# A graph attention layer on eight cores: x scores moved from VectorE to GpSimd and ScalarE, and four adjacency loads moved to ScalarE's queue

## The chip, the cores and the metric

The kernel runs on the eight cores of one Trainium2 chip. Each core has TensorE (PE in the profile, with its weight loads as PEld), VectorE (DVE), ScalarE (ACT), GpSimd (POOL) and SyncE (SP). They run their own instruction streams and meet at semaphores. Transfers are issued by an engine on a queue and are carried out by 16 DMA engines of the core. The cores exchange nothing: each makes 1024 of the 8192 output rows.

The metric is the device time of the slowest core, in microseconds. The kernel before took 143.77 us, the median of three runs (143.3 to 143.93).

## The reference, cut to what matters

```python
def _L0_gnn_ref(h, adj, W_w, a1, a2, gamma, beta):      # h is x: 8192 x 128, adj: 8192 x 8192
    Wh = h @ W_w.T
    si = Wh @ a1
    sj = Wh @ a2
    e = si[:, None] + sj[None, :]
    e = jnp.where(e >= 0, e, 0.2 * e)
    alpha = jax.nn.softmax(jnp.where(adj == 0, -1e9, e), axis=1)
    agg = alpha @ Wh
    elu = jnp.where(agg > 0, agg, jnp.expm1(agg))
    return _layer_norm(h + elu, gamma, beta)
```

(The case of rows without any neighbour is left out here.) Two scores per node are needed: `si`, of the core's own 1024 rows, and `sj`, of all 8192 nodes. The kernel never forms `Wh` for the scores: it forms `v1 = a1 W` and `v2 = a2 W`, and a score is the product of a row of x with such a vector, summed over 128 columns.

## The kernel before, in words

**Tiles.** The 8192 nodes are 64 tiles of 128. For each tile t a core loads 128 x 1024 integers of its transposed adjacency (`adj_sb`, 512 KB, 20 buffers). VectorE turns them into weights in one instruction of 1024 columns (`weights`, L633), and TensorE multiplies these into eight accumulators with the tile's 128 rows of x, which ScalarE has scaled beforehand (`scale_tile`, L485). A 129th column of x gives the softmax denominator.

**Stages.** The tiles are cut into four stages: 0 to 11, 12 to 23, 24 to 39, 40 to 63. Each stage uses as its reference the maximum of all scores up to its end, so before a stage starts, all x rows of that stage have to be loaded and scored. x comes in 16 groups of four tiles (258 KB each). The first three groups are loaded ahead of all and scored ahead of tile 0. The other 13 stand in the order of loads and of VectorE's work where the table `X_AT` puts them: the group is loaded before tile t+1 and scored on VectorE before that tile (L581: four instructions, each followed by one that reads the accumulator). The table `MAX_AT` puts the maximum of stages 1, 2 and 3 before tiles 7, 19 and 35 (`part_max`, L589). These are the tiles right after the last group of the stage, groups 5, 9 and 15. TensorE then turns the 128 partial maxima into a row (`column_max`, L314), ahead of its own products of the same tile. VectorE's `whole_max`, `gaps` and `rises` follow some tiles later, and ScalarE makes exponentials from them. At a stage's start ScalarE also rescales the eight accumulators (L479).

**Orders.** Every engine works in the order in which its code is written. SyncE issues all loads, in the order of `loads_of`: `aw_sb` (a1, a2 and W), x groups 0 to 2, `wgb_sb` (the tail), adjacency tile 0, and so on. From tile 20 on a load first waits until VectorE has used the buffer. The last 12 tiles come in two pieces. GpSimd sets constants, scales the first tile, and at the end takes four small powers.

**Start.** TensorE forms v1 and v2 as soon as `aw_sb` is there, with dummy products around that. VectorE scores the core's own rows and groups 0 to 2, the maximum goes through TensorE and back, and then the weights of tile 0 are made.

Of the kernel before, what the change touches and what calls it, by code (L numbers as in the profile page):

```python
# [9 lines left out]
ALU = mybir.AluOpType  # L10
# [4 lines left out]
P = 128  # L15
N = 8192
D = 128
# [10 lines left out]

BUFS = 20
SLOTS = 12  # L30
ENDS = 12
# [6 lines left out]
XB = 4  # L38
# [44 lines left out]
def gat_kernel(nc, x_flat, adj_flat, a_and_w, w_t_and_rows, out):  # L83

    ctx = ExitStack()
    with ctx:
# [73 lines left out]
        si_kept = sem("si_kept")  # L160
        scored = sem("scored")
        top_part = sem("top_part")
        max_done = sem("max_done")
# [35 lines left out]
        out_ready = sem("out_ready")  # L199
        out_stored = sem("out_stored")  # L200

        def flat(t):
# [32 lines left out]
        def _(sp):  # L235
# [5 lines left out]

            pieces = pieces_of()

            def piece(load):
                first, t, c0, c1 = pieces[load]
                return adj_flat[first:first + P * (c1 - c0)].rearrange("(p c) -> p c", p=P)

            def load_adj(t):
                if t >= BUFS:

                    sp.wait_ge(e_ready, t - BUFS + 1)
                sp.dma_start(adj_sb[:, t % BUFS, :], piece(f"a{t}")).then_inc(adj_loaded[t % BUFS], 16)  # L252

# [181 lines left out]
        def _(act):  # L435
# [32 lines left out]
            def rescale(s):  # L468
# [4 lines left out]
                for k in range(len(PARTS)):  # L473
# [4 lines left out]
                    for b in range(*PARTS[k]):  # L478
                        nc.scalar.activation(acc_of(b), acc_of(b), ACT.Copy,  # L479
                                             scale=shrink[:, s, b:b + 1]).then_inc(rescaled, 1)  # L480

            def scale_tile(t):

                act.wait_ge(q_joined, 1 if t < OWN else 2 + stage_of(t))
                nc.scalar.activation(table_of(t)[:, 0:D], x_sb[:, t, 0:D], ACT.Copy,  # L485
                                     scale=q_cols[:, t:t + 1]).then_inc(scaled, 1)
# [23 lines left out]
            def positive(k):  # L510
                b0, b1 = PARTS[k]
                for b in range(b0, b1):
                    nc.scalar.activation(agg[:, b, :], blocks_of(k, proj_ps[k])[:, b - b0, :], ACT.Relu,  # L513
                                         scale=rden[:, b:b + 1]).then_inc(pos_ready, 1)

            act.wait_ge(v_done, 1)
            nc.scalar.copy(v2_row, v2_ps).then_inc(v_ready, 1)
# [8 lines left out]
            keep(1)  # L526
            for t in range(1, STAGES[0][1]):
                scale_tile(t)
            act.wait_ge(rows_wide, 1)
            nc.scalar.copy(wide_sb[:, :, :].rearrange("p n k -> p (n k)"), wide_ps).then_inc(rows_ready, 1)  # L530
            act.wait_ge(rows_ready, 1)
            for s in range(1, len(STAGES)):
# [8 lines left out]
                for t in range(t0 + AHEAD, t1):  # L541
                    scale_tile(t)

            take_sums(0)
# [17 lines left out]
        def _(dve):  # L562
# [10 lines left out]
            def score(n):  # L573

                dve.wait_ge(x_loaded[n], 16)
                if n >= 2:

                    dve.wait_ge(scored, n - 1)
                for k in range(XB):
                    t = n * XB + k  # L580
                    ins = nc.vector.tensor_tensor_reduce(junk[:, n % 2, k, :], x_sb[:, t, 0:D], v2_row, 1.0,  # L581
                                                         0.0, ALU.mult, ALU.add, s_cols[:, t:t + 1])
                ins.then_inc(scored, 1)

            def part_max(s):
                t1 = STAGES[s][1]

                dve.wait_ge(scored, t1 // XB)
                nc.vector.reduce_max(top[:, 2 * s:2 * s + 1], s_cols[:, 0:t1], AX_X).then_inc(top_part, 1)  # L589
# [145 lines left out]
            for t in range(1, NT - ENDS):  # L735
                if t - 1 in X_AT:
                    score(X_AT[t - 1])
# [54 lines left out]
        def _(pool):  # L792
            def deviation(k):
# [4 lines left out]
                                        ALU.pow).then_inc(rstd_ready, 1)  # L798

            nc.gpsimd.memset(ident[:, :], 0.0).then_inc(consts_ready, 1)  # L800
            pool.wait_ge(consts_ready, 1)
# [7 lines left out]
            nc.gpsimd.tensor_scalar(own_scaled[:, 0, 0:D], x_sb[:, 0, 0:D], q_cols[:, 0:1], None,  # L809
                                    ALU.mult).then_inc(first_scaled, 1)  # L810
            for k in range(len(PARTS)):
                deviation(k)
# [45 lines left out]
```

## Time and profile before

| | before |
|---|---|
| time, median of 3 runs | 143.77 us |
| the profiled execution, its own time | 144.54 us |
| its span on the slowest core, first to last instruction | 141.8 us |
| spans of the eight cores | 140.3 to 141.8 us |
| PE / DVE / ACT / POOL busy | 92% / 82% / 30% / 3% |
| DMA, mean over the span | 273 GB/s |

The page is that of one execution on the slowest core. Busy shares are means over a start of about 12 us, the loop over tiles up to about 134 us, and an end of about 8 us; what binds in each is read from the chain and the waits, not from the shares. A DMA's time to landing counts from its issue, and so holds its time in the queue.

### The profile page before, as it was taken

The numbers are of one execution on the slowest core, as the hardware profiler recorded it, in microseconds if no ns is written. First come the engines' busy times: TensorE is split into PE (matmuls) and PEld (weight loads), VectorE is DVE, ScalarE is ACT, GpSimd is POOL, SyncE is SP. The second block draws the span as 40 slices with busy tenths as digits, with TensorE's granted clock in tenths as the row PEclk, the third lists the DMA queues.
The fourth block names the chain that finished last, engine by engine and source line by source line (L and its number), as shares of the span: only waits on it lengthen the run. The fifth ranks groups of instructions, "written<-read, shape, count | busy, mean of one in ns | idle before, by whom it ended". The sixth has DMA issues, their size and how long they took to land.

```text
span 141.7 us, 2935 instructions; the slowest of 8 cores (140.3 to 141.8 us)
## 1 busy us (share of the span) xinstructions
PE 130.4 (92%) x1091; PEld 123.9 (87%) x1091; DVE 116.8 (82%) x304; ACT 42.8 (30%) x141; POOL 4.6 (3%) x13
## 2 busy tenths in 40 slices
PE   4978999999989899999999899999999999999930
PEld 2746899999989899999998899999999999999910
DVE  0599989899789699878888998778788797968983
ACT  3119500038800026870000026992000000164430
POOL 3001000000000000000000000000000000002121
PEclk9999999999999999999999999999999999999998
DMA  4899999999999999999999999999999999300111
GB/s 105 178 320 307 346 329 329 334 348 313 309 365 305 311 282 313 344 350 323 316 346 329 330 340 291 319 315 302 346 344 276 338 345 295 114 0 0 56 37 56
DMA packets 14637, 38.62 MB, mean 273 GB/s; under 512 B 1568, under 2 KB 4384, under 8 KB 14624
## 3 DMA queue, kind: packets, MB, share of 16 engines
q1 hardware_dynamic: 14624, 38.45, 85.1%
q8 instruction: 8, 0.13, 0.3%
q14 instruction: 5, 0.04, 0.1%
HBM read 37.91 MB, written 0.52 MB: 271 GB/s over the span
## 4 chain that ended last, share of the span: by engine, by line
DMA 39%; PE 38%; SPq 14%; DVE 5%; issue 1%; ACT 1%; DVEq 0%
DMA adj_sb<-adj_flat 39%; PE acc L308 36%; SPq L252 8%; SPq L239 5%; DVE wgt L633 2%; DVE work L702 1%; DVE stats L685 1%; DVE agg L677 1%; DVE work L712 0%; PE p_two L385 0%; ACT work L507 0%; ACT agg L513 0%; PE p_one L385 0%; PE acc L385 0%; SPq L262 0%
## 5 line engine op out<-in xcount | busy, mean ns | idle before, releaser
L308 PE MATMUL acc<-x_sb,wgt 128*128 128x129 f32 x896 | 103.7, 276 | 1.9 <-DVE wgt L633 1.8
L308 PEld LDWEIGHTS acc<-x_sb,wgt 128*128 128x128 f32 x896 | 101.4, 192 | 3.7 <-DVE wgt L633 3.2
L633 DVE SCALAR_TENSOR_TENSOR wgt<-p_one,g_cols,adj_sb 128x1024 f32<-128x1024 f32 (+2 forms) x48 | 47.1, 1014 | 8.4 <-DMA adj_sb<-adj_flat 7.3
L633 DVE SCALAR_TENSOR_TENSOR wgt<-p_two,g_cols,adj_sb 128x1024 f32<-128x1024 f32 (+1 forms) x29 | 35.9, 1245 | 5.1 <-DMA adj_sb<-adj_flat 4.7
L485 ACT ACTIVATE x_sb<-x_sb,q_cols 128x128 f32<-128x128 f32 x56 | 17.2, 420 | 0.1
L308 PEld LDWEIGHTS acc<-own_scaled,wgt 128*128 128x128 f32 x128 | 14.7, 192 | 1.5 <-POOL own_scaled L809 0.9
L308 PE MATMUL acc<-own_scaled,wgt 128*128 128x129 f32 x128 | 15.4, 279 | 0.6 <-ACT x_sb L465 0.5
L581 DVE CUSTOM_DVE_ANT_0 junk<-x_sb,work 128x128 f32<-128x128 f32 x64 | 14.6, 287 | 0.9 <-DMA x_sb<-x_flat 0.8
L451 ACT ACTIVATE g_cols<-gap 128x12 f32<-128x12 f32 (+2 forms) x4 | 0.8, 212 | 43.5 <-DVE gap L602 43.5
L492 ACT COPY sums<-acc 128x258 f32<-128x258 f32 (+2 forms) x4 | 1.5, 375 | 29.4 <-PE acc L308 29.4
L296 PE MATMUL acc<-zeros 128*128 128x387 bf16 x21 | 6.2, 437 | 1.9 <-POOL zeros L805 1.9
L479 ACT ACTIVATE acc<-acc,shrink 128x129 f32<-128x129 f32 x24 | 6.5, 359 | 2.6 <-PE acc L308 2.6
L797 POOL TENSOR_TENSOR rstd<-var_eps,minus_half 128x2 f32<-128x2 f32 (+2 forms) x4 | 2.9, 733 | 123.8 <-DVE var_eps L696 123.8
L296 PEld LDWEIGHTS acc<-zeros 128*128 128x128 bf16 x21 | 2.6, 129 | 3.6 <-POOL zeros L805 1.9
L581 DVE DVE_READ_ACCUMULATOR2_ANT s_cols<- 128x1 f32 x64 | 5.3, 83 | 0.0
L568 DVE CUSTOM_DVE_ANT_0 junk<-x_sb,p_two 128x128 f32<-128x128 f32 x4 | 0.9, 285 | 5.3 <-PE p_two L393 5.3
L444 ACT ACTIVATE p_two<-agg 128x512 f32<-128x512 f32 x4 | 2.4, 600 | 4.8 <-DVE agg L616 4.8
L444 ACT ACTIVATE p_one<-agg 128x512 f32<-128x512 f32 x4 | 2.4, 602 | 4.4 <-DVE agg L616 4.4
L616 DVE TENSOR_SCALAR agg<-si_sb,top 128x512 f32<-128x512 f32 x7 | 3.4, 479 | 0.0
L668 DVE SCALAR_TENSOR_TENSOR work<-work,x_sb 128x256 f32<-128x256 f32 (+2 forms) x4 | 1.7, 424 | 1.2 <-ACT work L507 1.2
L702 DVE SCALAR_TENSOR_TENSOR work<-agg,mean_var,wide_sb 128x128 f32<-128x128 f32 x8 | 2.4, 342 | 0.0
L712 DVE SCALAR_TENSOR_TENSOR work<-work,rstd,wide_sb 128x128 f32<-128x128 f32 x8 | 2.4, 348 | 0.0
(68 smaller groups left out, 46.0 us busy)
## 6 DMA issues: line engine op xcount, KB each, us to landing
adj_sb<-adj_flat SPq DMA_DIRECT2D x52, 512.0 KB, 17.5
x_sb<-x_flat SPq DMA_DIRECT2D x16, 258.0 KB, 16.8
adj_sb<-adj_flat SPq DMA_DIRECT2D x12, 320.0 KB, 15.5
adj_sb<-adj_flat SPq DMA_DIRECT2D x12, 192.0 KB, 11.1
out<-work SPq DMA_DIRECT2D x2, 128.0 KB, 1.9
out<-work SPq DMA_DIRECT2D x1, 192.0 KB, 2.1
aw_sb<-a_and_w SPq DMA_DIRECT2D x1, 65.0 KB, 1.9
wgb_sb<-w_t_and_rows SPq DMA_DIRECT2D x1, 65.0 KB, 5.8
```

The source lines that it names most:

```text
L239: sp.dma_start(x_sb[:, first:first + count, :].rearrange("p b k -> p (b k)"), rows).then_inc(x_loaded[n], 16)
L252: sp.dma_start(adj_sb[:, t % BUFS, :], piece(f"a{t}")).then_inc(adj_loaded[t % BUFS], 16)
L296: nc.tensor.matmul(acc[:, n % BANKS, 0:3 * DB], zeros[:, 0:P], zeros[:, :], start=True, stop=True, skip_group_check=True)
L308: return nc.tensor.matmul(acc_of(b), wgt[:, t % SLOTS, b * P:(b + 1) * P], table_of(t), start=False, stop=t == NT - 1, skip_group_check=True)
L444: nc.scalar.activation((p_two, p_one)[s % 2][:, halves(h)], rise[:, halves(h)], ACT.Exp, scale=SLOPE - 1.0).then_inc(p_ready, 1)
L479: nc.scalar.activation(acc_of(b), acc_of(b), ACT.Copy, scale=shrink[:, s, b:b + 1]).then_inc(rescaled, 1)
L485: nc.scalar.activation(table_of(t)[:, 0:D], x_sb[:, t, 0:D], ACT.Copy, scale=q_cols[:, t:t + 1]).then_inc(scaled, 1)
L581: ins = nc.vector.tensor_tensor_reduce(junk[:, n % 2, k, :], x_sb[:, t, 0:D], v2_row, 1.0, 0.0, ALU.mult, ALU.add, s_cols[:, t:t + 1])
L616: nc.vector.tensor_scalar(rise[:, halves(h)], si, top_of(s), 0.0, ALU.add, ALU.max).then_inc(rise_ready, 1)
L633: return nc.vector.scalar_tensor_tensor(out=wgt[:, t % SLOTS, part], in0=(p_two, p_one)[s % 2][:, part], scalar=g_cols[:, t:t + 1], in1=ad ...
L702: nc.vector.scalar_tensor_tensor(out=work[:, b, :], in0=agg[:, b, :], scalar=mean_var[:, b, 0:1], in1=gamma_sb[:, :], op0=ALU.subtract, op ...
L797: nc.gpsimd.tensor_tensor(rstd[:, b0:b1], var_eps[:, b0:b1], minus_half[:, b0:b1], ALU.pow).then_inc(rstd_ready, 1)
```

## The change

Three things change. The 13 groups of x from the fourth on (`POOL_GROUPS`, groups 3 to 15) are no longer scored on VectorE. GpSimd multiplies a whole group (512 columns) with v2 in one instruction into one of two buffers, and ScalarE sums each of the four pieces with an activation that has an accumulator. ScalarE does that at fixed places of its order: group 3 after scaling tile 7, groups 4 and 5 after tile 11, groups 6 to 9 in one block after the last scaling of stage 1, and groups 10 to 15 in one block after the last scaling of stage 2. `part_max` on VectorE waits for these sums.

And the loads of adjacency tiles 0 to 3 are issued by ScalarE, as its first instructions; SyncE leaves them out.

```diff
+POOL_GROUPS = range(3, 16)
+FIRST_LOADS = 4
...
             def load_adj(t):
+                if t < FIRST_LOADS:
+                    return
                 if t >= BUFS:
...
+            def sum_products(n):
+                place = POOL_GROUPS.index(n)
+
+                act.wait_ge(multiplied, place + 1)
+                for k in range(XB):
+                    t = n * XB + k
+                    product = junk[:, 2 + place % 2, k, :]
+                    ins = nc.scalar.activation(product, product, ACT.Copy, accum_out=s_cols[:, t:t + 1])
+                ins.then_inc(summed, 1)
...
+            for t in range(FIRST_LOADS):
+                act.dma_start(adj_sb[:, t, :], piece(f"a{t}")).then_inc(adj_loaded[t], 16)
             act.wait_ge(v_done, 1)
...
-            for t in range(1, STAGES[0][1]):
+            for t in range(1, OWN):
                 scale_tile(t)
+            sum_products(3)
+            for t in range(OWN, STAGES[0][1]):
+                scale_tile(t)
+            sum_products(4)
+            sum_products(5)
...
                 for t in range(t0 + AHEAD, t1):
                     scale_tile(t)
+                if s + 1 < len(STAGES):
+                    for n in range(t1 // XB, STAGES[s + 1][1] // XB):
+                        sum_products(n)
...
             def part_max(s):
                 t1 = STAGES[s][1]
-
-                dve.wait_ge(scored, t1 // XB)
+                by_pool = len([n for n in POOL_GROUPS if n < t1 // XB])
+
+                dve.wait_ge(scored, t1 // XB - by_pool)
+                if by_pool:
+                    dve.wait_ge(summed, by_pool)
...
-                if t - 1 in X_AT:
+                if X_AT.get(t - 1, POOL_GROUPS[0]) not in POOL_GROUPS:
                     score(X_AT[t - 1])
...
+            def products(n):
+                place = POOL_GROUPS.index(n)
+
+                pool.wait_ge(x_loaded[n], 16)
+                if place >= 2:
+
+                    pool.wait_ge(summed, place - 1)
+                nc.gpsimd.tensor_tensor(junk[:, 2 + place % 2, :, :], x_sb[:, n * XB:(n + 1) * XB, 0:D],
+                                        v2_row.unsqueeze(1).broadcast_to([P, XB, D]),
+                                        ALU.mult).then_inc(multiplied, 1)
...
+            pool.wait_ge(si_scored, 2)
+            pool.wait_ge(v_ready, 1)
+            for n in POOL_GROUPS:
+                products(n)
             for k in range(len(PARTS)):
                 deviation(k)
```

VectorE before the change, around tile 35 (its weights wait for `adj_loaded15`), with what each row waits for:

```order
L633 SCALAR_TENSOR_TENSOR wgt<-p_two,g_cols,adj_sb 128x1024 [waits adj_loaded14,used]
L581 ISA junk,s_cols<-x_sb,work 128x128 [waits scored,x_loaded15]
L581 ISA s_cols 128x1
...
L589 TENSOR_REDUCE top<-s_cols 128x1 [waits scored]
L633 SCALAR_TENSOR_TENSOR wgt<-p_two,g_cols,adj_sb 128x1024 [waits adj_loaded15,used]
```

VectorE with the change, at the same place:

```order
L663 SCALAR_TENSOR_TENSOR wgt<-p_two,g_cols,adj_sb 128x1024 [waits adj_loaded14,used]
L619 TENSOR_REDUCE top<-s_cols 128x1 [waits summed,scored]
L663 SCALAR_TENSOR_TENSOR wgt<-p_two,g_cols,adj_sb 128x1024 [waits adj_loaded15,used]
```

The eight rows of group 15's scores are gone from VectorE, and the maximum ahead of tile 35 waits for ScalarE's sums.

ScalarE before the change, from the scaling of stage 1 (after the rescaling of the accumulators) to that of stage 2:

```order
L479 ACTIVATE acc<-acc,shrink 128x129 x8
L485 ACTIVATE x_sb<-x_sb,q_cols 128x128 x8
L451 ACTIVATE g_cols<-gap 128x16
L453 ACTIVATE q_cols<-gap 128x16
L444 ACTIVATE p_two<-agg 128x512 x2
L465 COPY x_sb<-q_cols 128x16
```

ScalarE with the change, at the same place:

```order
L485 ACTIVATE acc<-acc,shrink 128x129 x8
L501 ACTIVATE x_sb<-x_sb,q_cols 128x128 x8
L495 ACTIVATE junk,s_cols<-junk 128x128 x16
L457 ACTIVATE g_cols<-gap 128x16
L459 ACTIVATE q_cols<-gap 128x16
L450 ACTIVATE p_two<-agg 128x512 x2
L471 COPY x_sb<-q_cols 128x16
```

The 16 sums of groups 6 to 9 stand in one block behind the scaling of tile 23, which itself stands behind the rescaling.

SyncE's queue at the start, before the change (`aw_sb`, x groups 0 to 2, the tail, then adjacency tiles and x groups):

```order
L271 DMA aw_sb<-a_and_w 128x130
L239 DMA x_sb<-x_flat 128x516 x3
L262 DMA wgb_sb<-w_t_and_rows 128x130
L252 DMA adj_sb<-adj_flat 128x1024 x2
L239 DMA x_sb<-x_flat 128x516
```

SyncE's queue at the start with the change:

```order
L277 DMA aw_sb<-a_and_w 128x130
L249 DMA x_sb<-x_flat 128x516 x3
L268 DMA wgb_sb<-w_t_and_rows 128x130
L249 DMA x_sb<-x_flat 128x516 x2
L258 DMA adj_sb<-adj_flat 128x1024 x3
```

ScalarE's first rows with the change:

```order
L440 UNCONDITIONAL_BRANCH
L533 DMA adj_sb<-adj_flat 128x1024 x4
L535 ACT_TABLE_LOAD
L535 COPY work<-p_two 128x128
```

Adjacency tiles 0 to 3 leave SyncE's queue for the head of ScalarE's, so that groups 3 and 4 of x follow directly behind the tail.

## Rows read from the trace of the kernel before

**Rows 1.** The chain that ended last, in order of time: start us, us, what

```profile
58.44 16.82 DMA adj_sb<-adj_flat
...
75.35 1.29 DVE wgt L633
...
76.69 3.84 PE acc L308 x32
80.53 0.11 PE p_one L314
80.64 43.10 PE acc L308 x384
```

**Rows 2.** Stretches of core 5: busy by engine (x instructions), PEclk, DMA share, GB/s

```profile
0.00:3.50 3.50, 1.57 (x5) 0.74 (x6) 0.00 (x0) 1.28 (x1) 1.10 (x8) 1.00 0.43 100
3.50:7.00 3.50, 3.50 (x17) 2.40 (x16) 1.73 (x17) 0.60 (x3) 0.00 (x0) 1.00 0.95 186
14.00:76.00 62.00, 60.77 (x517) 58.38 (x516) 53.76 (x147) 18.46 (x64) 0.00 (x0) 1.00 0.99 327
```

**Rows 3.** Waits from 12.3 to 81 us: us in total, times, longest

```profile
DVE wgt L633 <- DMA adj_sb<-adj_flat: 7.2, 11, 1.8
PEld acc L308 <- DVE wgt L633: 3.9, 10, 1.0
```

**Rows 4.** Timeline 14 to 17 us, TensorE at tiles 1 and 2: start us, us [idle before]

```profile
14.43 1.86 PEld L308 LDWEIGHTS acc<-own_scaled,wgt 128*128 128x128 f32 x16 [0.29 <-DVE wgt L633]
16.47 3.65 PEld L308 LDWEIGHTS acc<-own_scaled,wgt 128*128 128x128 f32 x32 [0.18 <-DVE wgt L633]
```

**Rows 5.** SyncE's queue, timeline around 60 us: the load of x group 15

```profile
60.36 1.44 SPq L239 DMA_DIRECT2D x_sb<-x_flat  x1
```

**Rows 6.** The tile x_sb, window on that load alone: its issue to landing

```profile
DMA to landing us min/median/max: 16.8/16.8/16.8
```

**Rows 7.** Timeline around tiles 33 to 35: start us, us, engine, line, operation, tiles [idle before]

```profile
75.35 2.56 DVE L633 SCALAR_TENSOR_TENSOR wgt<-p_two,g_cols,adj_sb 128x1024 f32<-128x1024 f32 x2 [0.73 <-DMA adj_sb<-adj_flat]
76.69 3.65 PEld L308 LDWEIGHTS acc<-x_sb,wgt 128*128 128x128 f32 x32 [1.00 <-DVE wgt L633]
77.82 0.28 DVE L581 CUSTOM_DVE_ANT_0 junk<-x_sb,work 128x128 f32<-128x128 f32 x1
78.03 0.29 DVE L581 CUSTOM_DVE_ANT_0 junk<-x_sb,work 128x128 f32<-128x128 f32 x1
...
78.78 0.22 DVE L589 TENSOR_REDUCE top<-s_cols 128x1 f32<-128x64 f32 x1
78.92 2.47 DVE L633 SCALAR_TENSOR_TENSOR wgt<-p_two,g_cols,adj_sb 128x1024 f32<-128x1024 f32 x2
80.25 0.14 PEld L314 LDWEIGHTS p_one<-ident,top 128*128 128x128 f32 x1
80.37 2.76 PEld L308 LDWEIGHTS acc<-x_sb,wgt 128*128 128x128 f32 x24
```

**Rows 8.** Groups by line and shape: busy us, mean ns of one | idle before

```profile
L633 DVE SCALAR_TENSOR_TENSOR wgt<-p_two,g_cols,adj_sb 128x1024 f32<-128x1024 f32 x27 | 34.3, 1281 | 5.8 <-DMA adj_sb<-adj_flat 5.0 <-PE acc L308 0.5
L485 ACT ACTIVATE x_sb<-x_sb,q_cols 128x128 f32<-128x128 f32 x56 | 17.2, 420 | 0.1
L581 DVE DVE_READ_ACCUMULATOR2_ANT s_cols<- 128x1 f32 x64 | 5.3, 83 | 0.0
L809 POOL TENSOR_SCALAR own_scaled<-x_sb,q_cols 128x128 f32<-128x128 f32 x1 | 0.6, 610 | 9.7 <-ACT q_cols L453 9.7
```

**Rows 9.** ScalarE's timeline, scaling of tiles 16 to 23 behind the rescaling

```profile
35.17 2.16 ACT L479 ACTIVATE acc<-acc,shrink 128x129 f32<-128x129 f32 x8 [1.23 <-PE acc L308]
37.19 2.48 ACT L485 ACTIVATE x_sb<-x_sb,q_cols 128x128 f32<-128x128 f32 x8
```

**Rows 10.** DMA, window 0 to 3.5 us in 40 slices: busy tenths

```profile
DMA  0000000000000000000166653596808599999559
```

**Rows 11.** SyncE's queue at the start, timeline: aw, x groups 0 to 2, tail, adjacency

```profile
0.73 0.38 SPq L271 DMA_DIRECT2D aw_sb<-a_and_w  x1
1.16 1.36 SPq L239 DMA_DIRECT2D x_sb<-x_flat  x3
2.56 0.43 SPq L262 DMA_DIRECT2D wgb_sb<-w_t_and_rows  x1
3.04 0.90 SPq L252 DMA_DIRECT2D adj_sb<-adj_flat  x2
```

**Rows 12.** ScalarE's timeline, 0 to 6 us

```profile
0.72 1.28 ACT L517 ACT_TABLE_LOAD   x1 [0.72 <-PEq L833]
5.27 0.27 ACT L517 COPY work<-p_two 128x128 f32<-128x128 f32 x1 [3.26 <-PE p_two L393]
```

**Rows 13.** The tile x_sb, window on the load of x group 2: issue, landing

```profile
L239 SPq DMA_DIRECT2D x_sb<-x_flat x1: 429/429/429, 2.1 to 2.1; - x1
...
DMA to landing us min/median/max: 5.5/5.5/5.5
```

**Rows 14.** Timeline 7.7 to 13 us: score of group 2, TensorE's tile 0

```profile
7.81 0.29 DVE L581 CUSTOM_DVE_ANT_0 junk<-x_sb,work 128x128 f32<-128x128 f32 x1
...
12.28 1.86 PEld L308 LDWEIGHTS acc<-own_scaled,wgt 128*128 128x128 f32 x16 [0.92 <-POOL own_scaled L809]
```

More of the change, by code:

```diff
@@ L161, in gat_kernel @@
         scored = sem("scored")
+        multiplied = sem("multiplied")
+        summed = sem("summed")
         top_part = sem("top_part")
@@ L200, in gat_kernel, with piece @@
         out_stored = sem("out_stored")
+        pieces = pieces_of()
+        def piece(load):
+            first, t, c0, c1 = pieces[load]
+            return adj_flat[first:first + P * (c1 - c0)].rearrange("(p c) -> p c", p=P)
         def flat(t):
@@ L240, in load_x @@
                     x_loaded[n], 16)
[L242 to L246, printed above, removed]
             def load_adj(t):
+                if t < FIRST_LOADS:
+                    return
                 if t >= BUFS:
@@ L575, in score @@
                 dve.wait_ge(x_loaded[n], 16)
-                if n >= 2:
-                    dve.wait_ge(scored, n - 1)
+                place = len([m for m in range(n) if m not in POOL_GROUPS])
+                if place >= 2:
+                    dve.wait_ge(scored, place - 1)
                 for k in range(XB):
                     t = n * XB + k
-                    ins = nc.vector.tensor_tensor_reduce(junk[:, n % 2, k, :], x_sb[:, t, 0:D], v2_row, 1.0,
+                    ins = nc.vector.tensor_tensor_reduce(junk[:, place % 2, k, :], x_sb[:, t, 0:D], v2_row, 1.0,
                                                          0.0, ALU.mult, ALU.add, s_cols[:, t:t + 1])
@@ L798, in deviation @@
                                         ALU.pow).then_inc(rstd_ready, 1)
+            def products(n):
+                place = POOL_GROUPS.index(n)
+                pool.wait_ge(x_loaded[n], 16)
+                if place >= 2:
+                    pool.wait_ge(summed, place - 1)
+                nc.gpsimd.tensor_tensor(junk[:, 2 + place % 2, :, :], x_sb[:, n * XB:(n + 1) * XB, 0:D],
+                                        v2_row.unsqueeze(1).broadcast_to([P, XB, D]),
+                                        ALU.mult).then_inc(multiplied, 1)
             nc.gpsimd.memset(ident[:, :], 0.0).then_inc(consts_ready, 1)
```

## The prediction

> **What bounds the kernel now.** I read the chain that ended last first. Up to 75 us it is a sequence of adjacency transfers; from 76.7 us on it is TensorE's products without a break [rows 1]. So the loop has two parts. In the first, the loads set the pace: from 14 to 76 us the DMA engines are busy for 0.99 of the time and move 327 GB/s [rows 2]. This is the stretch in which the 16 x groups travel beside the adjacency. In the second, no x is left to load and TensorE is the slower one. The end is therefore fixed by when TensorE gets past tiles 33 to 35, near 76 to 80 us; what follows takes the same time in both kernels, unless VectorE falls behind.
>
> Second, the waits from 12.3 to 81 us: VectorE waits 7.2 us for adjacency tiles, TensorE 3.9 us in ten pieces for VectorE [rows 3]. That is all that TensorE can lose at its start without being late at tile 35, less 0.29 and 0.18 us that stand at tiles 1 and 2 and remain [rows 4]: about 3.4 us.
>
> Third, the timeline at tile 35, on which the change acts. Group 15 is issued at 60.36 us and lands 16.8 us later, at 77.2 us [rows 5, 6]. VectorE is then on tile 34, scores from 77.82, makes the maximum at 78.78 and the weights of tile 35 at 78.92; TensorE starts tile 35 at 80.37 us, right behind tile 34 [rows 7]. From landing to TensorE's tile 35 that is 3.2 us.
>
> **VectorE's relief.** 52 scores leave it. They follow each other every 0.21 us [rows 7], so 10.9 us. I count this as nothing: it lies in the stretch where VectorE waits 7.2 us for adjacency [rows 3], and freeing buffers sooner does not speed up DMA engines that are busy all the time [rows 2]. After 81 us VectorE has no scores in either kernel.
>
> **The new chain at tile 35.** In place of VectorE's 0.85 us, a group now takes landing, GpSimd's product, four sums on ScalarE, the maximum, and only then the weights of tile 35, since VectorE's maximum stands ahead of them in its order.
> - GpSimd's product of 512 columns is not in this trace. Below, VectorE's four scores, 4 x 0.21 = 0.85 us [rows 7]; above, four times GpSimd's 0.61 us for 128 columns [rows 8], 2.44. I take 1.7, the middle.
> - ScalarE's four sums: below, its pace in scaling, where eight take 2.48 us and one 0.42, so (2.48 - 0.42)/7 = 0.29 each after the first, 3 x 0.29 + 0.42 = 1.3 us [rows 8, 9]; above, four that do not overlap, each with an accumulator read as on VectorE, 4 x (0.42 + 0.083) = 2.0 [rows 8]. I take 1.6.
> - Hand-overs: TensorE starts 0.05 us after the weights of tile 33 (75.35 + 1.28 against 76.69) [rows 7, 8]. To GpSimd, to ScalarE and to VectorE I take 0.1 each: 0.35 in all.
> - Maximum to weights 0.14 us [rows 7], weights 1.28 us [rows 8].
>
> The sum is 1.7 + 1.6 + 0.35 + 0.14 + 1.28 = 5.1 us (3.9 to 6.2) against 3.2: tile 35 is late by 1.9 us (0.7 to 3.0), if group 15 lands as before.
>
> GPSIMD Engine Reference of the Trainium skill, section Elementwise — side-by-side cycle accounting, has a two-input product of 2048 float columns at 4497 ns; scaled to 512 that is an estimate of 1.1 us, the chain would be 4.5 us, and the forecast 0.6 us lower. No row here shows such an instruction.
>
> At tiles 7 and 19 the same chain stands behind groups 5 and 9, but lateness there is made up while TensorE still waits for loads. At tile 19 ScalarE also has 16 sums behind the scaling that ended at 37.19 + 2.48 = 39.7 us [rows 9]; four groups of 1.6 take 6.4. That hides behind seven tiles of TensorE.
>
> **What the early loads give.** The DMA engines idle until 1.66 us (19 of 40 slices of 3.5 us) [rows 10] and then are not at pace: 100 GB/s in the first 3.5 us, 186 in the next [rows 2]. At 327 GB/s from 1.66 to 7 us they would have moved 1.75 MB; they moved 1.0. The missing 0.75 MB are 2.3 us, the upper bound. The lower comes from busy shares: idle 3.5 x 0.57 - 1.66 = 0.33 us, and 3.5 x 0.05 = 0.18, together 0.5 us [rows 2]. From 3.5 to 7 us the engines are 0.95 busy with slow packets, which more queued work need not cure. I take 1.4 us, the middle. All loads are then earlier by this, group 15 and tile 33 among them. ScalarE's four issues take about 0.43 us each (SyncE's pace in [rows 11]) and stand ahead of its table load; its first copy starts only at 5.27 us [rows 12], which hides them: 0.72 + 4 x 0.43 + 1.28 = 3.7 us.
>
> So on this core tile 35 moves by 1.9 - 1.4 = +0.5 us.
>
> **What the early loads cost.** ScalarE's 2 MB now compete with `aw_sb` and x groups 0 to 2, on which the start hangs. Group 2 is issued at 2.1 and lands 5.5 us later, at 7.6 [rows 13]; its score starts at 7.81, and TensorE's tile 0 follows at 12.28 [rows 14]. Bounds for its landing: 7.6 if SyncE's queue is not disturbed. If both queues share evenly, it lands when `aw_sb`, three groups and four tiles, (65 + 3 x 258 + 4 x 512) KB = 2.96 MB, have passed: at 327 GB/s from 1.66 us that is 10.7; at the old pace to 7 us (1.0 MB) and 327 GB/s after, 13.0. I take 10.9. TensorE then starts 3.3 us late and has 3.4 us to lose: this path ends 0.1 us earlier than before, just under the first, and no dearer than nothing so long as group 2 lands by 11.
>
> DMA: Bandwidth & Descriptors of the Trainium skill, section Queues, rings and completion order, says that each DMA engine takes packets in turn from the queues that have work. By that rule group 2 would wait for about as many adjacency packets as it and what is ahead of it have themselves, which is the even sharing; the trace has one queue of loads and can't show it.
>
> **Sum.** The profiled execution takes 144.54 us (141.8 us of span and 2.7 around it), 0.77 above the median of 143.77. On it: 144.54 + 0.5 = 145.0; two paths within 0.6 us of each other on eight cores, of which the slowest counts, add an estimated 0.1 to 0.2. That is +0.6 on the median: 144.4 us.
>
> **The rivals.**
> A, the start decides. Group 2 lands at up to 13.0 us, TensorE starts 5.4 us late against 3.4 to lose: +2.0, so 145.8 us. For it: x packets are slow at the start even alone. Against it: the 327 GB/s reached later. It decides from a landing of about 11.5 us on.
> B, the sums decide. Product and sums near the upper ends and loads only 0.9 us earlier: 6.0 - 3.2 - 0.9 = +1.9, 145.7 us; with 2.0 us per group ScalarE's block at tile 19 would be late as well. Against it: both engines idle otherwise.
> C, the loads win, on the other side. Loads 2.3 us earlier, the chain 4.3 us, group 2 not after 9.7: 4.3 - 3.2 - 2.3 = -1.2, 142.6 us. For it: the engines had 0.57 idle at the start. Against it: group 2 must hardly be held up by the tiles that make the loads early.
>
> **How the numbers follow.** A measurement here tells 0.5% (0.72 us) from no change. The forecast, a shift between -0.3 and +1.4 us (143.5 to 145.2) set by group 15's chain, has 0.42: 0.02 of it faster, 0.32 the same, 0.08 slower. A has 0.22 (0.05 the same, 0.17 slower), B 0.18 (0.02, 0.16), C 0.18 (0.15 faster, 0.03 the same). Together: faster 0.17, same 0.42, slower 0.41. The range is 143.0 to 146.0: C reaches below it, and the ends of A and B above it, with 0.1 each.
>
> **What would show it.** Right: VectorE idle ahead of the maximum at tile 35, released by ScalarE; TensorE waiting there for VectorE, and hardly between tiles 1 and 30; the first products at about 15.5 us; over 250 GB/s from 3.5 to 7 us; a product of about 1.7 us and about 0.4 us for a sum. Wrong: first products before 14 us (then C), or after 16.5 (then A); sums that take over 0.5 us each (then B); the weights slower than 1.28 us while GpSimd multiplies, for which I counted nothing.

## The result and the profile after

The changed kernel takes 147.88 us (median of 6, 147.09 to 148.51) against 143.85 us for the kernel before on the same chip (median of 6): a ratio of 1.0279, 95% interval 1.0239 to 1.0319. Ratios, here and below, compare executions in the faster of the two states in which a program on eight cores runs, so that they can differ a little from the quotient of the medians. The changed kernel is slower, and the prediction (144.4 us, range 143.0 to 146.0) was wrong. What happened is the mechanism of rival A, the start decides, at about twice its price.

The profiled execution takes 147.66 us, with a span of 145.3 us on the slowest core, core 1. The other cores span 142.7 to 145.3. First the chain that ended last on core 1: start us, us, what.

```profile
2.09 13.01 DMA x_sb<-x_flat
...
20.52 12.51 PE acc L314 x112
...
40.36 14.78 PE acc L314 x128
...
55.25 28.81 PE acc L314 x256
...
84.17 43.10 PE acc L314 x384
```

Before, this chain was adjacency transfers up to 75 us [rows 1]. Now it is one transfer, x group 2, issued at 2.09 us and landing at 15.10, and from 20.5 us on TensorE's products, broken only where a stage ends. The last long piece, 384 products, takes 43.10 us in both kernels and starts at 84.17 us in place of 80.64 [rows 1]. These 3.53 us are the difference of the spans (145.3 against 141.8), so all of the loss arises ahead of tile 35, and nothing after it matters.

It can be followed on these two cores step by step. Group 2 lands at 15.10 us in place of 7.6 [rows 13], 7.5 later. TensorE's tile 0 starts at 20.16 in place of 12.28 [rows 14], 7.9 later. From there to the last long piece TensorE takes 64.0 us in place of 68.4, so it makes up 4.35. 3.6 of these are waits for VectorE, which were 3.9 us [rows 3] and are 0.3 now; the rest was not followed. 7.9 - 4.35 = 3.5 us. The 0.3 us, over the whole span, are the last figure of this row (line, engine, operation, tiles, count, busy us, mean ns, then the idle time before it and what ended most of it):

```profile
L314 PEld LDWEIGHTS acc<-x_sb,wgt 128*128 128x128 f32 x896 | 101.1, 192 | 0.7 <-DVE wgt L663 0.3
```

All eight cores show the same. What follows is worked out from each core's own trace; us, sorted by the landing of group 2; the last column is what the core's DMA engines had moved by 7 us.

| core | group 2 lands | TensorE starts tile 0 | span | MB by 7 us |
|---|---|---|---|---|
| 0 | 12.7 | 17.8 | 142.7 | 1.35 |
| 5 | 12.9 | 17.8 | 142.8 | 1.39 |
| 6 | 12.9 | 18.0 | 144.3 | 1.42 |
| 2 | 13.2 | 18.3 | 143.7 | 1.41 |
| 4 | 13.5 | 18.6 | 143.4 | 1.05 |
| 3 | 14.7 | 19.8 | 144.8 | 1.06 |
| 1 | 15.1 | 20.2 | 145.3 | 1.09 |
| 7 | 15.4 | 20.4 | 145.3 | 1.12 |

Core 7 gets group 2 2.6 us later than core 0 and also ends 2.6 us later; cores 6 and 2 end later than their landing says, for a reason that comes below (the clock). The last column parts the cores into two halves: of two neighbours (0 and 1, 2 and 3, 4 and 5, 6 and 7) one has moved 1.35 MB or more by 7 us, the other 1.12 or less, and the second is the one that gets group 2 later. The same holds for every pair in the traces of e1, e3, e6, e7, e9 and e10, which all have loads on ScalarE's queue at the start; before, all eight cores have 0.95 to 1.03 MB. It is not always the same core of a pair, and why one falls behind no run here shows.

From landing to tile 0 is 4.9 to 5.1 us on every core, and was 4.5 to 4.8 before. The difference is TensorE's clock. TensorE's products for the column maximum and behind it, dummy products among them, stand between the two. Here is the first of them on core 1 of the changed kernel, on its core 2, and on core 5 before (start us, us, engine, line, operation, tiles, idle before):

```profile
16.32 0.47 PE L320 MATMUL p_two<-ident,top 128*128 128x128 f32 x1 [2.41 <-DVE top L619]
14.46 0.47 PE L320 MATMUL p_two<-ident,top 128*128 128x128 f32 x1 [3.44 <-DVE top L619]
8.99 0.32 PE L314 MATMUL p_two<-ident,top 128*128 128x128 f32 x1 [1.12 <-DVE top L589]
```

On core 2 the granted clock is 0.50 at this time, that is 1.2 GHz in place of 2.4 (its rows stand further below, where the missing term is told), and the product on core 1 is as slow. In e7, with 22 more dummy products, this product takes 0.32 us on all eight cores, and from landing to tile 0 is 4.5 us on all of them.

Now why group 2 is so late. Stretches of core 1: length, busy time by engine (x instructions; PE, PEld, DVE, ACT, POOL), PEclk, DMA share, GB/s. The 1.00 under PEclk is no reading here: the trace has no record of this core's clock ahead of 20.2 us (18.0 on core 0, of which a row follows later).

```profile
0.00:3.50 3.50, 1.57 (x5) 0.73 (x6) 0.00 (x0) 0.05 (x1) 1.10 (x8) 1.00 0.29 68
3.50:7.00 3.50, 1.32 (x5) 0.60 (x4) 0.00 (x0) 1.23 (x1) 0.00 (x0) 1.00 0.98 244
7.00:10.50 3.50, 2.06 (x8) 0.96 (x7) 0.62 (x5) 0.27 (x1) 0.00 (x0) 1.00 0.97 298
10.50:14.00 3.50, 3.05 (x10) 1.59 (x10) 2.09 (x20) 0.85 (x2) 0.00 (x0) 1.00 0.95 280
```

The kernel before, core 5, from 7 us on:

```profile
7.00:10.50 3.50, 2.14 (x15) 1.16 (x13) 3.43 (x30) 0.52 (x1) 0.00 (x0) 1.00 1.04 316
10.50:14.00 3.50, 2.97 (x24) 2.30 (x23) 3.27 (x6) 3.37 (x12) 0.61 (x1) 1.00 0.95 298
```

Summed over four stretches of 3.5 us, core 1 of the changed kernel has moved 3.5 x (68 + 244 + 298 + 280) kB = 3.12 MB by 14 us; core 5 of the kernel before, with 100 and 186 in the first two [rows 2], 3.15 MB. On the core that sets the time the early loads moved no byte more: they moved other bytes first. (Over all eight cores it is 222 to 244 GB/s from 0 to 14 us, against 224 to 229 before; the 239 to 244 are those of cores 0, 2, 5 and 6, which get group 2 first.) Which bytes, the DMA queues of core 0 show for the time up to 12.73 us, when its group 2 lands (q10 is ScalarE's queue, q1 SyncE's: packets, MB, share of 16 engines):

```profile
q10 hardware_dynamic: 570, 2.09, 50.5%
q1 hardware_dynamic: 702, 0.97, 30.7%
```

By then all but 0.01 of ScalarE's 2.10 MB had set out. The even sharing that the prediction named as its upper case is what takes place, and the 3.06 MB in all are close to its 2.96.

### The profile page after: what moved, and what is told of

It is laid out like the page before. It is cut to its first block, busy times and chain, and to the rows that moved or that the text cites. A ratio compares the mean times of both kernels' runs of the same rounds, so it can differ in the third digit from the quotient of the medians.

```text
span 145.3 us, 2950 instructions; the slowest of 8 cores (142.7 to 145.3 us)
## 1 busy us (share of the span) xinstructions
PE 131.0 (90%) x1091; PEld 124.2 (85%) x1091; DVE 106.6 (73%) x200; ACT 58.5 (40%) x245; POOL 19.9 (14%) x26
## 4 chain that ended last, share of the span: by engine, by line
PE 78%; DMA 9%; DVE 8%; issue 1%; SPq 1%; ACT 1%; DVEq 0%
PE acc L314 73%; DMA x_sb<-x_flat 9%; DVE wgt L663 3%; DVE agg L646 1%; PE acc L302 1%; PE acc L296 1%; DVE junk L608 1%; PE p_one L309 1%; DVE work L732 1%; SPq L249 1%; DVE stats L715 1%; DVE agg L707 1%; DVE work L742 0%; PE p_two L391 0%; ACT work L523 0%
## 5 line engine op out<-in xcount | busy, mean ns | idle before, releaser
L314 PE MATMUL acc<-x_sb,wgt 128*128 128x129 f32 x896 | 102.4, 275 | 0.1
L663 DVE SCALAR_TENSOR_TENSOR wgt<-p_one,g_cols,adj_sb 128x1024 f32<-128x1024 f32 (+2 forms) x48 | 45.9, 1012 | 2.7 <-DMA adj_sb<-adj_flat 2.6
L663 DVE SCALAR_TENSOR_TENSOR wgt<-p_two,g_cols,adj_sb 128x1024 f32<-128x1024 f32 (+1 forms) x29 | 35.0, 1240 | 2.0 <-DMA adj_sb<-adj_flat 1.8
L837 POOL TENSOR_TENSOR junk<-x_sb,work 128x512 f32<-128x512 f32 x13 | 15.3, 1185 | 42.2 <-DMA x_sb<-x_flat 22.5
L495 ACT ACTIVATE junk<-junk 128x128 f32<-128x128 f32 x52 | 15.3, 303 | 2.4 <-POOL junk L837 2.4
L314 PE MATMUL acc<-own_scaled,wgt 128*128 128x129 f32 x128 | 14.6, 275 | 0.0
L495 ACT ACTIVATION_READ_ACCUMULATOR junk<-junk 128x1 f32 x52 | 10.1, 195 | 0.0
L302 PE MATMUL acc<-zeros 128*128 128x387 bf16 x21 | 7.8, 528 | 1.9 <-POOL zeros L846 1.9
L646 DVE TENSOR_SCALAR agg<-si_sb,top 128x512 f32<-128x512 f32 x7 | 4.7, 666 | 0.0
L608 DVE CUSTOM_DVE_ANT_0 junk<-x_sb,work 128x128 f32<-128x128 f32 x12 | 2.8, 289 | 2.5 <-DMA x_sb<-x_flat 2.5
## 6 DMA issues: line engine op xcount, KB each, us to landing
x_sb<-x_flat SPq DMA_DIRECT2D x16, 258.0 KB, 15.9
adj_sb<-adj_flat SPq DMA_DIRECT2D x12, 192.0 KB, 10.9
```

Source lines behind the costliest of these rows:

```text
L302: nc.tensor.matmul(acc[:, n % BANKS, 0:3 * DB], zeros[:, 0:P], zeros[:, :], start=True, stop=True, skip_group_check=True)
L314: return nc.tensor.matmul(acc_of(b), wgt[:, t % SLOTS, b * P:(b + 1) * P], table_of(t), start=False, stop=t == NT - 1, skip_group_check=True)
L495: ins = nc.scalar.activation(product, product, ACT.Copy, accum_out=s_cols[:, t:t + 1])
L608: ins = nc.vector.tensor_tensor_reduce(junk[:, place % 2, k, :], x_sb[:, t, 0:D], v2_row, 1.0, 0.0, ALU.mult, ALU.add, s_cols[:, t:t + 1])
L646: nc.vector.tensor_scalar(rise[:, halves(h)], si, top_of(s), 0.0, ALU.add, ALU.max).then_inc(rise_ready, 1)
L663: return nc.vector.scalar_tensor_tensor(out=wgt[:, t % SLOTS, part], in0=(p_two, p_one)[s % 2][:, part], scalar=g_cols[:, t:t + 1], in1=ad ...
```

## The experiments

Each kernel is the kernel before or the changed one with a small edit. The kernel before measured 144.65 us beside e1 to e4, 144.6 beside e5 to e8, and 144.73 beside e9 to e11. Ratios are to it.

**e1: the early loads alone.** The scores go back to VectorE; ScalarE still issues four adjacency tiles at the start.

```diff
-POOL_GROUPS = range(3, 16)
+POOL_GROUPS = range(3, 3)
...
-            sum_products(3)
...
-                if X_AT.get(t - 1, POOL_GROUPS[0]) not in POOL_GROUPS:
+                if t - 1 in X_AT:
```

> The four adjacency loads stay on ScalarE's queue, all scores go back to VectorE. Theory 1 (the start decides: x groups 0 to 2 share the DMA engines with the four tiles, TensorE starts 6 to 8 us late and then runs without a break): group 2 lands at 12.5 to 15.5 us and the time is that of the changed kernel, 147 to 148.3 us. Theory 2 (the way of the scores over GpSimd and ScalarE decides): not above 145 us.

Measured: 147.95 us, 1.0231 (1.0187 to 1.0276). Group 2 lands at 12.8 to 15.3 us, TensorE starts at 17.9 to 20.4. Its chain has the same two pieces as that of the changed kernel:

```profile
2.09 13.23 DMA x_sb<-x_flat
...
84.29 43.11 PE acc L314 x384
```

So the early loads by themselves make the loss.

**e2: the scores alone.** GpSimd and ScalarE make the scores; all loads are SyncE's again.

```diff
-FIRST_LOADS = 4
+FIRST_LOADS = 0
```

> The scores stay on GpSimd and ScalarE, SyncE issues all loads again. Theory 1: TensorE starts at 12.3 to 13 us as before; the chain at tile 35 is, with the product of 1.19 us and the sums of 4 x 0.5 us seen in the changed kernel, 1.19 + 2.0 + 0.35 + 0.14 + 1.28 = 5.0 us against 3.2, so 1.7 us later: 145.5 us, with TensorE waiting for VectorE at tile 35. Theory 2: 147 us or more.

Measured: 145.58 us, 1.0051 (1.0022 to 1.0080). TensorE starts at 12.3 to 12.8 us as before, and reaches tile 35 at 80.4 to 81.5 in place of 78.7 to 80.4. Timeline of core 0 at tile 35 (start us, us, engine, line, operation, tiles, idle before):

```profile
77.38 1.18 POOL L837 TENSOR_TENSOR junk<-x_sb,work 128x512 f32<-128x512 f32 x1 [2.79 <-DMA x_sb<-x_flat]
78.60 0.31 ACT L495 ACTIVATE junk<-junk 128x128 f32<-128x128 f32 x1 [2.70 <-POOL junk L837]
...
79.97 0.22 DVE L619 TENSOR_REDUCE top<-s_cols 128x1 f32<-128x64 f32 x1 [1.94 <-ACT junk L495]
80.11 2.46 DVE L663 SCALAR_TENSOR_TENSOR wgt<-p_two,g_cols,adj_sb 128x1024 f32<-128x1024 f32 x2
...
81.44 0.74 PEld L314 LDWEIGHTS acc<-x_sb,wgt 128*128 128x128 f32 x6 [1.06 <-DVE wgt L663]
```

This is the new chain of the prediction, and here TensorE does wait for it, 1.06 us. It measures 81.44 - 77.38 = 4.1 us against 3.2 before [rows 7], so +0.9; the ratio makes it 0.7 us, the medians differ by 0.9.

**e3: one early load in place of four.**

```diff
-FIRST_LOADS = 4
+FIRST_LOADS = 1
```

> As the changed kernel, but ScalarE issues only adjacency tile 0. Theory 1 with a lateness in proportion to the bytes that compete: group 2 lands at about 7.7 + 7.5/4 = 9.6 us, TensorE starts at 14.3, less than the 3.4 us that it can lose, and tile 35's chain sets the end: 145.1 us. If a single competing tile already costs most of it: 147 us. Theory 2: 147 us or more.

Measured: 144.98 us, 1.0026 (0.9995 to 1.0057). Group 2 lands at 8.0 to 9.9 us and TensorE starts at 12.9 to 15.3, all within what it can make up. Group 15 lands at 76.4 to 77.2 us (75.8 to 77.1 before): this load, issued earlier, does not bring the later ones forward.

**e4: four loads on ScalarE's queue, but only once group 2 has landed.**

```diff
-            for t in range(FIRST_LOADS):
-                act.dma_start(adj_sb[:, t, :], piece(f"a{t}")).then_inc(adj_loaded[t], 16)
...
+            act.wait_ge(x_loaded[2], 16)
+            for t in range(FIRST_LOADS):
+                act.dma_start(adj_sb[:, t, :], piece(f"a{t}")).then_inc(adj_loaded[t], 16)
```

> As the changed kernel, but ScalarE issues its four loads only when x group 2 has landed. Theory 1: the start is as before or up to 1.5 us late (tile 0 lands at 12 to 13 us), inside what TensorE can lose; tile 35's chain sets the end: 145 to 145.7 us. Theory 2: 147 us or more.

Measured: 149.55 us, 1.0336 (1.0275 to 1.0396): a miss, and the slowest of all. Group 2 lands at 7.2 to 7.7 us as it should. But now adjacency tile 0, issued on ScalarE's queue at 7.3 to 7.7 us, lands at 15.9 to 17.3 us, while tile 4 of SyncE's queue, which is needed later, is there at 11.7 to 12.7. The sharing is only the second part of this. The first packet of ScalarE's queue sets out at 11.5 to 11.9 us on all eight cores, some 4 us after its issue; until then loads pass that SyncE had issued earlier. The queues of core 1 from 7.7 to 11.8 us (packets, MB, share):

```profile
q1 hardware_dynamic: 407, 1.24, 95.7%
q10 hardware_dynamic: 1, 0.00, 0.6%
```

From 12 to 17 us the two then share, 244 packets against 217. Why ScalarE's queue does not get its turn earlier was not settled. VectorE waits for tile 0 on core 1 (us in total, times, longest):

```profile
DVE wgt L664 <- DMA adj_sb<-adj_flat: 8.2, 3, 6.0
```

TensorE starts at 16.8 to 18.2 us, which by itself would be mostly made up. The rest is TensorE's clock. Stretches of core 1, columns as above (PEclk is the granted clock, 1.00 for 2.4 GHz and 0.50 for 1.2):

```profile
12.00:17.00 5.00, 0.00 (x0) 0.00 (x0) 0.00 (x0) 5.00 (x22) 2.49 (x3) 0.85 1.00 306
17.00:20.00 3.00, 1.77 (x8) 1.80 (x9) 1.93 (x3) 1.33 (x9) 0.00 (x0) 0.50 1.02 355
20.00:23.50 3.50, 3.50 (x23) 3.50 (x22) 2.04 (x2) 1.54 (x9) 1.18 (x1) 0.67 1.00 331
```

TensorE has no product from 12 to 17 us; the clock falls in this stretch, and its first products then run at 0.50 until 22.3 us. Tiles 0 to 6 take 16.1 us on this core, against 12.7 to 12.9 on six cores of the changed kernel: 3.2 to 3.4 us that nothing gives back.

**e5: the longer chain taken out of e2.** Groups 5, 9 and 15, behind which a maximum stands, are scored by VectorE; the other ten stay on GpSimd and ScalarE.

```diff
-POOL_GROUPS = range(3, 16)
-FIRST_LOADS = 4
+POOL_GROUPS = [n for n in range(3, 16) if n not in (5, 9, 15)]
+FIRST_LOADS = 0
...
-            sum_products(5)
...
-                        sum_products(n)
+                        if n in POOL_GROUPS:
+                            sum_products(n)
```

> As the run with the scores moved and all loads on SyncE's queue (0.5% above the kernel before), but groups 5, 9 and 15, on which the maxima wait at once, are scored on VectorE. If the longer chain from a group's landing to the maximum is what cost that 0.5%: the kernel before, a ratio of 0.998 to 1.002, with no wait of the maximum for ScalarE. If GpSimd or ScalarE slow something else (the weights, the rescaling): 1.004 or more. VectorE's ten scores fewer give nothing, since loads bind.

Measured: 144.46 us, 0.9981 (0.9941 to 1.0021). The 0.5% of e2 goes when the longer chain goes. And 40 scores fewer on VectorE gain nothing that can be measured.

**e6: the early tiles in packets of half the size.** ScalarE issues eight loads of 512 columns in place of four of 1024; the bytes are the same.

```diff
-                act.dma_start(adj_sb[:, t, :], piece(f"a{t}")).then_inc(adj_loaded[t], 16)
+                for h in range(2):
+                    act.dma_start(adj_sb[:, t, halves(h)], piece(f"a{t}")[:, halves(h)]).then_inc(adj_loaded[t], 16)
...
```

(VectorE's waits for these tiles, left out here, count both halves.)

> As the changed kernel, but ScalarE issues each of its four tiles as two loads of 512 columns, so that the same 2 MB travel in packets of 2 KB. Sharing packet by packet: while the 32 packets per engine of aw and x groups 0 to 2 pass, 32 half packets pass, 1 MB; group 2 lands at about 2.3 + 11.6 x 1.9/3.0 = 9.7 us, TensorE starts at 14.7, and the ratio to the kernel before is 1.005 to 1.01. Sharing by bytes, or a queue that is served first: group 2 at 13 to 15 us as in the changed kernel and 1.023 to 1.028.

Measured: 146.05 us, 1.0078 (1.0036 to 1.0119). Group 2 lands at 10.1 to 12.5 us, TensorE starts at 14.6 to 17.0. The queues from 4 to 12 us on core 1 (packets, MB, share), first of the changed kernel, then of e6:

```profile
q10 hardware_dynamic: 410, 1.49, 62.4%
q1 hardware_dynamic: 398, 0.73, 33.5%
```

```profile
q10 hardware_dynamic: 647, 1.18, 52.1%
q1 hardware_dynamic: 645, 0.99, 43.5%
```

Two queues that both have work get as many packets each, within 3%, whatever a packet holds. A packet of the profile is here one row of a tile in one partition. In the changed kernel an early packet of ScalarE's carries twice the bytes of one of SyncE's (1.49 MB in 410, against 0.73 in 398), so SyncE's queue gets a third of the bytes; with half packets its part rises from 33% to 46%, and group 2 comes 2.6 to 2.9 us earlier. DMA: Bandwidth & Descriptors of the Trainium skill, section Queues, rings and completion order, has each DMA engine take turns between the queues that have work, a packet at a time, where the page's packet is several descriptors. These traces agree that the queues take turns, 410 against 398 and 647 against 645; how many rows one turn has, they do not show, and e4 shows a queue that waits some 4 us for its first turn.

**e7: 22 more dummy products ahead of the first tile,** so that TensorE is not idle while it waits for group 2.

```diff
-            warm(7)
+            warm(13)
...
-            warm(4)
+            warm(10)
...
-            warm(6)
+            warm(16)
```

> As the changed kernel with 22 more dummy products on TensorE in the three waits of the start, so that its granted clock neither stays at 1.2 GHz nor falls back. If the slow clock at the start is a part of the loss: 0.4 to 0.8 us less than the changed kernel, 1.022 to 1.025. If only the landing of group 2 counts: 1.027 to 1.028.

Measured: 147.03 us, 1.0109 (1.0028 to 1.0189), more gained than expected, but with a wide interval (the medians alone, 147.03 against 144.6, give 1.017), and not measured beside the changed kernel. So both were run again on one chip.

**e9: the changed kernel again. e10: the kernel of e7 again, beside it.**

> The changed kernel itself once more, beside the next run on one chip, so that the two can be set against each other. Both theories: 1.023 to 1.032 times the kernel before (first time 1.0279), x group 2 landing at 12.7 to 15.4 us, TensorE starting its first tile at 17.8 to 20.4.

> The changed kernel with 22 more dummy products ahead of the first tile, again, now beside the changed kernel on one chip. Theory 1 (the late start costs the wait for x group 2, and beside it a clock that is down while TensorE waits): the first seven tiles take 12.9 to 13.2 us in place of 13.2 to 13.9, so 0.3 to 0.9 us below the changed kernel, ratio to before 1.018 to 1.025. Rival (the clock has no share, the earlier 1.0109 was a run with an earlier landing of x group 2): the same time as the changed kernel within 0.3 us. Rival (the clock is most of the loss): 2 us or more below it, 1.012 or less.

Measured: e9 147.52 us, 1.0178 (1.0102 to 1.0253), below the ratio that was expected: its time is 0.4 us shorter than the first time, and the kernel before took 0.9 us longer here. Measured twice, the loss is thus 2.8 and 1.8%. e10 measured 147.22 us, 1.0170 (1.0109 to 1.0231). The two are 0.3 us apart, with overlapping runs (146.88 to 148.96 and 146.98 to 147.40). So the larger gain of e7 does not hold, and dummy products are no cure: what is left of the loss is the wait for group 2, which lands between 12.6 and 15.7 us in both.

**e8: another way to relieve the bound.** The kernel before, with five stages in place of four, so that the x loads are spread to tile 43 and not to tile 35.

```diff
-STAGES = [(0, 12), (12, 24), (24, 40), (40, NT)]
+STAGES = [(0, 12), (12, 24), (24, 36), (36, 48), (48, NT)]
...
-X_AT = {1: 3, 3: 4, 6: 5, 12: 6, 14: 7, 16: 8, 18: 9, 24: 10, 26: 11, 28: 12, 30: 13, 32: 14, 34: 15}
-MAX_AT = {6: 1, 18: 2, 34: 3}
+X_AT = {1: 3, 3: 4, 6: 5, 12: 6, 15: 7, 18: 8, 24: 9, 27: 10, 30: 11, 36: 12, 38: 13, 40: 14, 42: 15}
+MAX_AT = {6: 1, 18: 2, 30: 3, 42: 4}
...
```

> The kernel before (no score moved, no load moved) with five stages, 0-11, 12-23, 24-35, 36-47 and 48-63, and the x groups spread up to tile 43 instead of 35. If what bounds the first half are the bytes that have to land by tile 35, 4.2 MB of x among them, TensorE keeps about 3 of the 3.9 us that it waits: 141 us, a ratio of 0.98, less what one more stage costs (rescaling and about 2 us of VectorE). If VectorE's work or the stage changes bind instead: 1.0 or more.

Measured: 144.48 us, 0.9977 (0.9939 to 1.0014): a miss. TensorE gets to tile 35 at 76.5 to 79.3 us, 1.8 earlier in the mean of the cores, but then waits again. The chain that ended last, on core 2, is of loads to beyond 110 us:

```profile
83.49 17.22 DMA adj_sb<-adj_flat
...
113.16 10.95 DMA adj_sb<-adj_flat
```

The x loads that no longer stand ahead of tile 35 now stand ahead of the last tiles. That the whole load then bounds this kernel, from the first byte on, is a reading that fits the DMA engines' busy share, 0.99 to 1.00 from 14 to 113 us on core 2 and 0.99 to 1.01 on core 5 before; what the fifth stage itself costs was not separated.

**e11: e8 and e2 together.**

```diff
+POOL_GROUPS = range(3, 16)
+FIRST_LOADS = 0
...
-STAGES = [(0, 12), (12, 24), (24, 40), (40, NT)]
+STAGES = [(0, 12), (12, 24), (24, 36), (36, 48), (48, NT)]
...
```

> The kernel before with the x loads spread over five stages (to tile 43) and the scores of groups 3 to 15 on GpSimd and ScalarE, no load moved to ScalarE. With five stages alone the time was 0.9977 and TensorE waited late, at 88 to 95 us and again at 117 to 128 us. Theory 1 (those late waits are for the loads, VectorE's relief is worth nothing): 0.997 to 1.004 with the late waits still there, 0.3 to 2.5 us each. Rival (VectorE was late at those places, with x work beside adjacency work): the waits at 88 to 95 us go, and the time falls to 0.985 to 0.993.

Measured: 144.69 us, 0.9995 (0.9967 to 1.0024). Between 80 and 135 us VectorE still waits for the loads on core 7, 7.5 us in 12 waits, as it did in e8 (7.4 in 13):

```profile
DVE wgt L663 <- DMA adj_sb<-adj_flat: 7.5, 12, 1.5
```

So the scores on VectorE were not what held it there. No kernel of these is measurably faster than the kernel before.

## Why the prediction was wrong

**The step that failed: when group 2 lands.** The prediction took 10.9 us, with 13.0 as the upper bound; it is 12.7 to 15.4. Its sum of bytes, 2.96 MB ahead of the last packet of group 2, was right: 3.06 MB had passed on core 0. What was wrong is the pace. I let these bytes move at 327 GB/s from 1.66 us on, a pace that the kernel before comes near only after 7 us (316 and 298 above) and has from 14 us on [rows 2], although the first stretches of the same view stood beside it with 100 and 186. On core 0 they moved at 240 GB/s, taken over the time from 0 to 12.73 us:

```profile
0.00:12.73 12.73, 8.01 (x25) 3.90 (x25) 2.71 (x24) 2.40 (x4) 1.10 (x8) 1.00 0.81 240
```

The upper bound, worked out with the old pace, is close to what these bytes do take on core 0 (12.7). It fell short for the slowest core, which moved 228 GB/s up to 15.1 us, and on which 0.4 MB more of SyncE's queue had passed by then (1.34 MB on core 1, against 0.97). That the slowest of eight cores sets the time was in the sum with 0.1 to 0.2 us; their landings are 2.6 us apart, and the late half is the one of each pair of neighbours that had moved 1.05 to 1.12 MB by 7 us, not 1.35 to 1.42. That a core can fall behind its neighbour stood in no row of the kernel before.

**The second term that failed: what early loads give.** 1.4 us was taken, between 0.5 and 2.3. Group 15 lands at 75.2 to 76.3 us, mean 75.9, against 75.8 to 77.1, mean 76.5: 0.6 us. In e1 the mean is 76.9 and in e9, the changed kernel again, 76.8, which is nothing. The term rested on the idle 0.57 of the first stretch [rows 2, 10], as if a second queue would fill it. On the slowest core it did not: the share of that stretch is 0.29 now, with 68 GB/s, and 3.12 against 3.15 MB have moved by 14 us. Half of the cores moved 0.2 MB more by then, but those were not the ones that set the time.

**Rival A** had the mechanism and the condition (from a landing of about 11.5 us on) right. Its price, +2.0 us, was 5.4 late less 3.4 to lose; measured on the profiled cores it is 7.9 less 4.35. What TensorE can make up was under-rated by a microsecond, what it loses by 2.5. The sign that the prediction had named for it, first products after 16.5 us, stands on all eight cores (17.8 to 20.4); the 250 GB/s from 3.5 to 7 us that were to show the forecast right are passed on five cores (255 to 329), which start late all the same, and missed on cores 1, 3 and 7 (219 to 248), and so told nothing.

**The new chain at tile 35** was taken at 5.1 us (3.9 to 6.2); it measures 4.1 in e2. The product is 1.18 us (taken 1.7), the four sums 1.28, from 78.60 to 79.88 (taken 1.6), the hand-overs 0.04, 0.09 and 0.05. These groups of the changed kernel show why the sums are cheap: mean ns of one behind each bar.

```profile
L837 POOL TENSOR_TENSOR junk<-x_sb,work 128x512 f32<-128x512 f32 x13 | 15.3, 1185 | 42.2 <-DMA x_sb<-x_flat 22.5 <-ACT junk L495 19.8
L495 ACT ACTIVATE junk<-junk 128x128 f32<-128x128 f32 x52 | 15.3, 303 | 2.4 <-POOL junk L837 2.4
L495 ACT ACTIVATION_READ_ACCUMULATOR junk<-junk 128x1 f32 x52 | 10.1, 195 | 0.0
L663 DVE SCALAR_TENSOR_TENSOR wgt<-p_two,g_cols,adj_sb 128x1024 f32<-128x1024 f32 x27 | 33.5, 1276 | 2.0 <-DMA adj_sb<-adj_flat 1.8
```

A sum takes 303 ns and its accumulator read 195, but they overlap, so that the next follows 0.29 us later. The product's 1.18 us is near the estimate of 1.1 us that the prediction worked out from the GPSIMD Engine Reference of the Trainium skill, section Elementwise — side-by-side cycle accounting; the page's 4497 ns are those of an addition of two inputs, not, as the prediction has it, of a product. The weights on VectorE stay at 1276 ns beside GpSimd's products (1281 before [rows 8]), as the forecast counted.

In the changed kernel this chain is hidden. Timeline of core 1 around tile 35:

```profile
75.87 1.18 POOL L837 TENSOR_TENSOR junk<-x_sb,work 128x512 f32<-128x512 f32 x1 [1.93 <-DMA x_sb<-x_flat]
...
78.46 0.22 DVE L619 TENSOR_REDUCE top<-s_cols 128x1 f32<-128x64 f32 x1 [2.10 <-ACT junk L495]
78.60 1.27 DVE L663 SCALAR_TENSOR_TENSOR wgt<-p_two,g_cols,adj_sb 128x1024 f32<-128x1024 f32 x1
...
83.78 0.14 PEld L320 LDWEIGHTS p_one<-ident,top 128*128 128x128 f32 x1
83.90 1.20 PEld L314 LDWEIGHTS acc<-x_sb,wgt 128*128 128x128 f32 x10
```

VectorE does idle 2.10 us ahead of the maximum, released by ScalarE, as foretold; but tile 35's weights are ready at 79.87 us and TensorE comes to them at 83.90, since it started 7.9 us late. The two costs of the change do not add up: the late start covers the longer chain, which is why e1 alone (1.0231) and the whole change cannot be told apart.

**VectorE's relief worth nothing:** right. With 40 scores moved and neither cost there, e5 measures 0.9981 (0.9941 to 1.0021).

**A term that was missing: the clock.** While group 2 is late, TensorE has less to do, and its clock is low: on all eight cores in at least a part of the stretch ahead of tile 0, where it costs some 0.5 us (5.1 us from landing to tile 0, against 4.5 in e7), and on two cores also in the first tiles. Core 2 of the changed kernel, columns as above:

```profile
10.00:14.00 4.00, 1.01 (x4) 0.15 (x1) 1.68 (x15) 0.00 (x0) 0.00 (x0) 0.50 0.99 291
14.00:16.50 2.50, 2.04 (x9) 1.52 (x10) 2.09 (x14) 0.45 (x1) 0.00 (x0) 0.50 0.99 336
16.50:20.00 3.50, 3.50 (x17) 2.57 (x16) 3.34 (x4) 3.30 (x13) 2.90 (x3) 0.57 0.97 327
20.00:33.00 13.00, 13.00 (x119) 13.00 (x118) 10.36 (x14) 5.79 (x33) 1.82 (x2) 1.00 0.99 339
```

Its tiles 0 to 6 take 13.3 us and those of core 6 13.8, against 12.7 to 12.9 on the other six: the reason why these two end later than their landing says. They are not the slowest cores, and e10 is 0.3 us below e9, within the spread of the runs; for the kernel's time this term stays within some tenths.

## What to carry over

A load that was issued earlier on a second queue found little idle bandwidth here: it took turns, packet by packet, with the loads on which the start hangs, and with packets twice as large it took two thirds of the bytes. Before moving a load forward, add up the bytes that will then stand ahead of the last load that the first computation needs, and divide by the GB/s of that same stretch of the profile, not by the pace of the steady part. Then ask of each microsecond "to lose" at the start whether the slowest core has it too: the cores need not get the same bandwidth.

## What the runs showed of the hardware

- Two queues with work share by packets and not by bytes: 410 against 398 packets and 1.49 against 0.73 MB from 4 to 12 us (core 1); halving one queue's packets moved the other's load from 12.7 to 15.4 us to 10.1 to 12.5 (e6).
- In the first 3.5 us a core moved little, also with four more loads issued: 47 to 106 GB/s on the eight cores before, 45 to 134 in the changed kernel.
- With loads on both queues at the start, one core of each pair of neighbours had moved 0.2 to 0.4 MB more by 7 us than the other, and got group 2 earlier (every pair of seven traces; 1.35 to 1.42 against 1.05 to 1.12 MB in the changed kernel). Before, the cores were alike.
- A load issued on ScalarE's queue while SyncE's had loads under way set out only 4 us later, behind 1.24 MB of SyncE's (e4, core 1).
- The granted clock fell to 0.50 within a stretch in which TensorE had no product for 5 us (e4), and rose again only at 20.6 to 23.5 us, 3 to 6 us after tile 0 had begun; seven tiles then take 16.1 to 17.0 us in place of 12.7 to 12.9. This is why e4, with the earlier start, is the slower kernel.
